# Four graph layers in one kernel: the empty columns of the last tile no longer gathered or scattered, the first table's zero rows filled from a small tile

## The edit

Three edits:

1. `filled(s)` lists the columns of tile s that hold at least one edge: all 8, but 0, 2, 4 and 6 of the last tile. The loops over columns of all gathers and of the scatter run over it. Waits that count finished indirect DMAs of the last tile are lowered by LACK = 64 for each pass (4 columns x 16); in stage k, where that tile is the first of half 0, all counts of half 0 are.
2. In stage k POOL zeroes half 0 of GA before its first gather and waits for it.
3. The zeros for table[0] come from half 0 of XN (128 x 512), read 25 times by a step of 0, and no longer from XD. The destination is then written in runs of 512 elements, 8 rows each.

```diff
+        def filled(s):
+
+            return [j for j in range(8) if s * SE + j % 2 * HW + j // 2 * 128 < E]
+
+        LACK = 16 * (8 - len(filled(NS - 1)))
+
+        def landed(s, k, passes=1):
+
+            return k * 128 * passes - (LACK * passes if isinstance(s, int) and s == NS - 1 else 0)
+
         def gather_ends(pool, s):
             for buf, look in ((GA, src_i), (GB, dst_i)):
-                for j in range(8):
+                for j in filled(s):
...
-                sp.dma_start(table[0][EP:2 * EP, :].rearrange("(p c) f -> p (c f)", p=128), XD[:, :]).then_inc(S("init"), 16)
+                sp.dma_start(table[0][EP:2 * EP, :].rearrange("(s p j) f -> p s (j f)", p=128, j=8),
+                             XN[:, 0:1, :].to_broadcast([128, NS, HW])).then_inc(S("init"), 16)
...
-                pool.memset(XD[:, :], 0.0).then_inc(S("fill"), 1)
+                pool.memset(XN[:, 0, :], 0.0).then_inc(S("fill"), 1)
...
-                for j in range(8):
+                for j in filled(s):
                     pool.indirect_dma_start(GA[:, par, j * D:(j + 1) * D], None, table_k,
...
-                    pe.wait_ge(T("gathered"), k * 256)
+                    pe.wait_ge(T("gathered"), landed(s, k, 2))
...
-                    pe.wait_ge(S1(f"gathered{par}"), k * 128)
+                    pe.wait_ge(S1(f"gathered{par}"), landed(s, k))
...
-                    for j in range(8):
+                    for j in filled(r):
                         pool.indirect_dma_start(out, bass.IndirectOffsetOnAxis(ap=seg_i[:, r * 8 + j:r * 8 + j + 1], axis=0),
...
+                pool.memset(GA[:, 0, :], 0.0).then_inc(S6("pads"), 1)
+                pool.wait_ge(S6("pads"), 1)
                 gather(0)
                 gather(1)
...
-                pool.wait_ge(S6("scattered0"), 128 * (NS // 2 + 1))
+                pool.wait_ge(S6("scattered0"), 128 * (NS // 2 + 1) - LACK)
...
-                    dve, T, s, par, k, "scattered", 0 if isinstance(s, int) and s < 2 else 128 * (k - 1)), unrolled=True)
+                    dve, T, s, par, k, "scattered", 0 if isinstance(s, int) and s < 2 else 128 * (k - 1) - (LACK if par == 0 else 0)), unrolled=True)
...
-                    pe.wait_ge(T("gathered"), k * 128)
+                    pe.wait_ge(T("gathered"), k * 128 - (LACK if par == 0 else 0))
```

More of the change, by code:

```diff
@@ L1110, in sums @@
                     yield 0
-                    pe.wait_ge(T("gathered"), k * 128)
+                    pe.wait_ge(T("gathered"), landed(s, k))
                     transpose4(pe, bank, GA[:, par, :]).then_inc(T("sums_fm"), 1)
@@ L1444, in states @@
                     yield 2
-                    pe.wait_ge(S4(f"gathered{par}"), k * 128)
+                    pe.wait_ge(S4(f"gathered{par}"), landed(s, k))
                     pe.wait_ge(S4(f"read{par}"), k)
```

## What the kernel has to compute

```
x = _layernorm(x + _L0_gnn_ref(x, L0_gnn_proj_cosim, L0_gnn_W_ffn, L0_gnn_b_ffn, src, dst), axis=-1)
x = _layernorm(x + _L1_gnn_ref(x, edge_attr_2, src, dst, ...), axis=-1)
x = _layernorm(x + _L2_gnn_ref(x, edge_index, L2_gnn_W, ...), axis=-1)
x = _layernorm(x + _L3_gnn_ref(x, edge_index, L3_gnn_W1, ...), axis=-1)
```

## The kernel as it stood

| | us |
|---|---|
| runs: median (lowest to highest) | 2699.4 (2697.2 to 2706.0), n = 3 |
| profiled execution | 2703.0 |
| its span, first to last instruction | 2701.2 |
| DVE busy | 1884.7 (70%) |
| POOL busy | 1462.7 (54%) |
| PE busy | 1404.1 (52%) |
| ACT busy | 795.8 (29%) |
| mean granted PE clock | 0.741 of 2.4 GHz |

### One profiled run, no edit

One profiled execution on the slowest core, in us unless ns is written; L12 is line 12 of the kernel. 1 busy time (PEld: TensorE's weight loads), 2 busy tenths in 40 slices (PEclk: granted clock), 3 DMA queues, 4 the chain that ended last, 5 costly groups with the idle time before them and its releaser, 6 DMA issues. The chain is left out here.

```text
span 2701.2 us, 25873 instructions
## 1 busy us (share of the span) xinstructions
PE 1404.1 (52%) x5742; PEld 842.1 (31%) x5742; DVE 1884.7 (70%) x3916; ACT 795.8 (29%) x1636; POOL 1462.7 (54%) x1409
## 2 busy tenths in 40 slices
PE   1443333325666688883665777507777533233332
PEld 1333333322333444441333455303333222111211
DVE  4887777775777599995886999766667665454543
ACT  0332222213455356661211555402222111010100
POOL 7777777737777566640001777500000077777776
PEclk9555655667878799996887999857777776566555
DMA  4433333331112233330011444300000011111010
GB/s 159 122 106 105 105 105 106 110 84 39 48 48 51 74 106 108 105 100 18 34 39 51 125 125 127 99 20 15 25 21 21 26 22 24 24 23 24 22 22 13
DMA packets 118512, 175.58 MB, mean 65 GB/s; under 512 B 36928, under 2 KB 43182, under 8 KB 118324
## 3 DMA queue, kind: packets, MB, share of 16 engines
q1 hardware_dynamic: 72052, 129.98, 14.3%
q0 software_dynamic: 44800, 44.60, 8.8%
q10 hardware_dynamic: 1600, 0.33, 0.1%
HBM read 89.27 MB, written 86.87 MB: 65 GB/s over the span
## 5 line engine op out<-in xcount | busy, mean ns | idle before, releaser
L447 POOL DMA_INDIRECT GA<-table,look_i x600 | 619.0, 1032 | 509.3 <-PEq L1440 230.0
L1596 POOL DMA_INDIRECT GA<-table,look_i x200 | 204.4, 1022 | 476.0 <-PEq L1670 415.4
L453 PE MATMUL P<-ident,GA 128*128 128x128 f32 x500 | 104.3, 345 | 449.2 <-DMA GA<-table,look_i 213.3
L253 POOL DMA_INDIRECT GA<-in_x,src_i x200 | 214.5, 1072 | 79.8 <-issue 71.4
L1604 POOL DMA_INDIRECT out_x<-work,seg_i x200 | 211.4, 1057 | 61.0 <-issue 61.0
L477 PE MATMUL P<-center,work 128*128 128x128 f32 x800 | 148.7, 346 | 179.6 <-DVE work L1662 177.1
L253 POOL DMA_INDIRECT GB<-in_x,dst_i x200 | 201.0, 1005 | 61.0 <-issue 61.0
L453 PEld LDWEIGHTS P<-ident,GA 128*128 128x128 f32 x500 | 70.4, 174 | 478.9 <-DMA GA<-table,look_i 227.7
L495 ACT ACTIVATE work<-P 128x512 f32<-128x512 f32 x100 | 59.7, 597 | 504.8 <-PE P L477 504.7
L596 PE MATMUL P<-center,work 128*128 128x128 f32 x984 | 159.6, 311 | 93.7 <-ACT work L639 68.8
L477 PEld LDWEIGHTS P<-center,work 128*128 128x128 f32 x800 | 134.5, 254 | 205.3 <-issue 117.3
(11 more groups left out here) (320 smaller groups left out, 3457.2 us busy)
## 6 DMA issues: line engine op xcount, KB each, us to landing
table<-work SPq DMA_DIRECT2D x175, 256.0 KB, 2.6
XN<-in_x SPq DMA_DIRECT2D x98, 256.0 KB, 2.7
out_x<-work SPq DMA_DIRECT2D x98, 256.0 KB, 2.3
GA<-table,look_i POOLq DMA_INDIRECT x800
XN<-in_src_pad SPq DMA_DIRECT2D x13, 512.0 KB
cols<-in_dst_pad SPq DMA_DIRECT2D x50, 128.5 KB, 4.8
table<-XD SPq DMA_DIRECT2D x1, 6400.0 KB
src_wide<-in_src_pad SPq DMA_DIRECT2D x12, 512.0 KB, 5.2
```

What stands on the lines that cost most here:

```text
L253: pool.indirect_dma_start(buf[:, s % 2, j * D:(j + 1) * D], None, a["x"], bass.IndirectOffsetOnAxis(ap=look[:, s * 8 + j:s * 8 + j + 1], a ...
L447: pool.indirect_dma_start(GA[:, par, j * D:(j + 1) * D], None, table_k, bass.IndirectOffsetOnAxis(ap=look[:, s * 8 + j:s * 8 + j + 1], axis=0)
L453: ins = pe.transpose(dst[:, q * 128:(q + 1) * 128], src[:, q * 128:(q + 1) * 128], ident[:, :])
L1596: pool.indirect_dma_start(GA[:, par, j * D:(j + 1) * D], None, table[3], bass.IndirectOffsetOnAxis(ap=look_i[:, r * 8 + j:r * 8 + j + 1], ...
```

## Expected

POOL was taken to bound stage k end to end, other stages gaining at their drains. Setup 6.9, a 5.3, c 3.1, d 0, h 3.0 and k 9.8 sum to 28.1 us: 2671.3 us from 2699.4, range 2661 to 2684.

## Measured

Faster: a run takes 1.2% less time than it did.

The changed kernel takes **2668.02 us** (median of five runs, 2664.76 to 2675.32) beside 2702.04 us for the kernel before on the same chip (five runs, 2697.21 to 2706.01). The ratio is 0.9882, with a 95% interval of 0.9864 to 0.99, so the gain is 27 to 37 us. The profiled execution has a span of 2666.2 us, where the one before had 2701.2.

A forecast was written before the change was run, and what follows sets the result against it.

The forecast's parts named there:

- Setup: Before stage a: shorter zeroing frees DVE's clamp and POOL's first gather, so stage a starts sooner, −6.9 us.
- The cover of 1.7 us: Setup: POOL allows stage a at 49.7, SP's fill at 48.0 if it keeps its time; 1.7 us between.
- the fill becomes the gate: Rival in the setup: fill at twice 18.8 us starts stage a 10.0 us late, total 2688 us; chance 0.08.
- The clamp: Setup: DVE's clamp of dst_i is held by POOL's zeroing; released, it takes 0.3 us, first gather near 5.3.
- Stage a: Last tile loses 8 gathers; gain limited to DVE's 5.26 us idle before it, −5.3 us.
- Stage c: Last tile loses four issues, some 5.3 us; gain limited by PE's 3.15 us idle, −3.1 us.
- stage h: Last tile's gathers end sooner, but ACT's copy of XD ends at 1738.74 and limits the gain, −3.0 us.
- drains all: Rival: drains of a, c, h give all issue time, 10.3, 5.3 and 5.3 us, total 2662 us; chance 0.12.
- Stage d: Dropped gathers covered by PE's and ACT's node work: 0 us, at most 5.3 without that cover.
- Stage k: 4 gathers and 4 scatters leave a never-waiting POOL queue, −10.2 us, less 0.4 for the memset: −9.8 us.
- The margin of the second tile's scatter: Stage k: lead of DVE's finished second tile over POOL's scatter shrinks from 6.4 to 1.6 us and holds.
- the prediction's own sign: Stage k: a wait of POOL before the second tile's scatter would prove the margin wrong.

The follow-up runs named there:

- experiment 8: Each partition's 25 fill runs adjacent: on the changed kernel 2674.13 us; on it with early fill, four gathers moved, pads zeroed on DVE, 2669.94 and 2668.72 us.
- Experiment 5: Changed kernel with stages a, c, d and h fetching only one column of the last tile instead of four, stage k unchanged: 2670.72 us, single run.
- experiment 4: Kernel before and changed kernel each run once more, unedited, for a second trace: 2693.7 and 2668.24 us, single runs.
- experiment 6: Changed kernel with the zero fill issued before SP waits for the loads instead of after: 2665.84 us, ratio 0.9876.

## Review

### Why the prediction was right, point by point

**Setup, −6.9 predicted, −6.0 measured.** Clamp and first gather came as worked out. The fill was taken at 20.5 us and took 20.3. What failed is the guess of 1.5 us between its landing and the start of the stage: it is 2.8 us (1.9 of SP's wait for the others, then 0.9). Read the other way, the 9.3 us of the old wait hid this length, since SP was then waiting for POOL. The cover of 1.7 us lost 1.3 by this distance, 1.5 by the longer fill and 0.3 because POOL's own gate came at 49.4 and not 49.7; it was −1.4, so the rival "the fill becomes the gate" came true, in its mildest form: 1.4 us, and not the 10 us of its price.

The Trainium skill, "DMA: Bandwidth & Descriptors", section "Latency and other measured facts", was weighed in the prediction for a pitch of hundreds of KB. By its first pair the fill would have come to 19.4 us, by its last to 39; experiment 8 shows no effect of the distance between a partition's runs here, 20.3 us on the changed kernel at either. The skill's figures are for the pitch from one partition's row to the next, which is another distance than the 256 KB between runs of one partition, so the run neither bears them out nor speaks against them.

**The clamp.** 7.38 us beside the long zeroing of XD, 7.52 beside it with the new form, and 0.27 behind the short one: the clamp was held until the zeroing ended. The Trainium skill, "SBUF — State Buffer", section "Who interferes with whom", says that whoever of DVE (in certain modes) and GpSimd starts first has the shared ports for the whole instruction and the other stands still; the trace agrees, with the end 0.11 us behind.

**Stage a, −5.3 predicted, −5.0 measured.** The reading that DVE's 5.26 us of idle time, and not the 10.3 us of dropped issues, is what there was to win held. Experiment 5 removed three more pairs of gathers and won nothing. **Stage c, −3.1 and −3.5; stage h, −3.0 and −3.1.** The same rule in both. In c a little more than PE's idle time came, and 0.8 us more with one column, so c's cap is soft; the rival "drains all", with 5.3 us in c and h, fell.

**Stage d, 0 and −1.4.** The drain itself did not change (+0.2), as predicted. The 1.4 us come from the head of the stage, 300 us ahead of the dropped gathers; see the last section.

**Stage k, −9.8 predicted, −12.0 measured.** This is the mis-sized term. From the start of the first indirect DMA to the end of the last, the queue took 535.5 to 537.4 us in the four traces with all columns and 523.3 to 525.2 in the four with eight fewer: 11.7 us less, where eight issues at 1.28 us are 10.2. The other 1.5 us are the net of the *remaining* issues becoming shorter and, in two of the four traces, the wait of 0.85 us. Their mean was known to be above the undisturbed length (1.32 to 1.36 against 1.28), and I took the disturbance as given; the last section shows what it is. The memset, taken at 0.4, let the queue start 0.27 us later, but this is no net cost: the first issue is as much shorter, and counts among the 1.5. The last 0.65 us come at the end, from the end of the last issue to the end of the span: 10.75 us in all four traces before and 10.1 in all four after. The prediction has no such term, and its cause wasn't looked for. The margin of the second tile's scatter, put at 1.6 us, is 1.3 in seven traces; in three it is used up and POOL waits (experiment 4). By the prediction's own sign the margin was wrong there. It took POOL's side from rows and DVE's as fixed, and DVE's side was 2.5 us later in the traces in which PE's clock stayed at 0.50.

**The sum.** By the means of the traces 6.0 + 5.0 + 3.5 + 0 + 3.1 + 12.0 is 29.6 us, and 31 with d. The prediction had 28.1, the timed runs 34 with an interval of 27 to 37. So the forecast of 2671.3 is 3.3 us from the measured 2668.0, but that is closer than the account is: the gain was forecast at 28.1 us and measured at 34, and 2.6 us of the difference vanish because the runs of the kernel before that stand beside the result have a higher median (2702.04) than those the forecast started from (2699.4). Every term but stage d's and the 0.65 us at the end of stage k has its mechanism in the traces; that the forecast lies so near to the measured time is in part luck. The spans of the first two traces differ by 35 us, and 4.9 of that stand in the untouched part of stage a, so two single traces don't prove the size of the gain.

### What to carry over

At the drain of a stage the gain of dropped work is the idle time of the *engine that is last in the chain*, read just before it takes the last piece, and not the issue time dropped; only a queue that never waits gives the whole of it. A margin of 1 or 2 us between two engines is not safe when a third one's clock differs from execution to execution. When a wait ends for an engine because another gate opened, the time behind that wait isn't the cost of the barrier; to know the cover of a second gate, look for an execution in which it is last, or move it as experiment 6 does. And before reading a few us out of two traces, look at a second trace of each kernel, stretch by stretch.

### What the runs showed of the chip that I had not expected

**An indirect DMA's issue on POOL is held by a DVE instruction with two inputs in SBUF.** From the changed kernel's stage k, POOL and DVE's scans in order of time:

```profile
2271.61 1.28 DVE L1643 TENSOR_TENSOR_SCAN XS<-MORE,car,XD 64x512 f32<-64x512 uint8 x1
2271.78 1.90 POOL L1607 DMA_INDIRECT GA<-table,look_i  x1 [0.31 <-issue]
2273.11 1.28 DVE L1643 TENSOR_TENSOR_SCAN XS<-MORE,car,XD 64x512 f32<-64x512 uint8 x1
2273.98 1.17 POOL L1607 DMA_INDIRECT GA<-table,look_i  x1 [0.30 <-issue]
2275.45 0.95 POOL L1607 DMA_INDIRECT GA<-table,look_i  x1 [0.30 <-issue]
```
```profile
2186.95 1.28 DVE L1643 TENSOR_TENSOR_SCAN work<-work,top,P 64x512 f32<-64x512 f32 x1
2188.01 0.95 POOL L1607 DMA_INDIRECT GA<-table,look_i  x1 [0.30 <-issue]
2188.45 1.27 DVE L1643 TENSOR_TENSOR_SCAN work<-work,top,P 64x512 f32<-64x512 f32 x1
2189.27 0.95 POOL L1607 DMA_INDIRECT GA<-table,look_i  x1 [0.30 <-issue]
```

The scan of MORE and XD, both in SBUF, ends at 2272.89, the issue at 2273.68; the next scan ends at 2274.39, the next issue at 2275.15. Both issues end some 0.8 us behind the scan, however long ago they began. The scan with P, which is in PSUM, has the same length and holds nothing. Over the changed kernel's first trace, 412 of POOL's 1,372 issues start during a DVE instruction that reads two tiles in SBUF. Of the 259 that start more than 0.3 us ahead of its end, 240 are longer than 1.08 us. Of the 314 that start during one with an input in P, none is, and of the other 646 three are. Single kinds: the scan of MORE and XD in stage k held 45 of the 50 issues that started in it, the product of work and small 14 of 18. In stage k 67 to 72 issues are held in each of the eight traces; what they take beyond the undisturbed 0.95 us (gather) or 0.98 us (scatter) is 25.6 to 27.3 us together in the four with all columns and 24.0 to 25.4 in the four with the columns dropped. The means differ by 1.5 us, the size of what the remaining issues of stage k gave beyond the forecast: POOL's issues fall otherwise against DVE's instructions. It is also why the memset is free: in both kernels a scan of MORE and XD ends 1.61 us after DVE's first memset, and the first gather 0.78 us behind it. That the input in SBUF is the cause rests on these coincidences; no run moved XD or MORE elsewhere. The Trainium skill, "SBUF — State Buffer", section "Who interferes with whom", says that a DVE instruction with two SBUF inputs contends with GpSimd instructions that read SBUF, and also that `tensor_tensor` was seen not to stall DMAs. By the first sentence POOL's issue, which reads its indices, would be held; the trace agrees with that one, and not with the second, since work<-work,bias_row held 22 of the 65 issues that started in it. Some 25 us of a stage that is POOL from end to end are thus the largest sum that I know of in this kernel now.

**PE's clock at the head of stage d.** The windows of 8 us from 16 to 40 us after the stage's start, of the kernel before, then of the changed kernel's second trace (busy us and instructions of PE, PEld, DVE, ACT, POOL, then the granted clock as a share of 2.4 GHz, DMA share, GB/s):

```profile
913.65:921.65 8.00, 6.21 (x40) 4.67 (x39) 5.16 (x11) 2.95 (x7) 6.17 (x7) 0.95 0.28 61
921.65:929.65 8.00, 4.88 (x19) 4.05 (x20) 7.54 (x15) 4.25 (x12) 6.17 (x7) 0.69 0.29 92
929.65:937.65 8.00, 7.51 (x32) 3.63 (x31) 5.44 (x11) 3.36 (x7) 6.17 (x7) 0.88 0.34 92
```
```profile
897.33:905.33 8.00, 6.66 (x30) 5.50 (x30) 4.86 (x9) 2.95 (x7) 6.17 (x7) 0.71 0.22 63
905.33:913.33 8.00, 5.92 (x34) 3.94 (x32) 7.46 (x17) 4.93 (x14) 6.17 (x7) 0.97 0.32 86
913.33:921.33 8.00, 7.10 (x33) 3.40 (x32) 7.73 (x15) 4.01 (x11) 6.17 (x7) 1.00 0.44 121
```

In both the clock is at 0.50 (1.2 GHz) in the stage's first 8 us and at 1.00 (2.4 GHz) from 40 us on. In the first trace it is up sooner, at 0.95, falls back to 0.69 in a window in which PE is busy 4.88 of 8 us, and is full only after the third; in the second trace it comes up later and stays, though PE is busy 5.92 of 8 us in that same window. The third tile is taken 40.3 us into the stage in the first and 38.0 in the second, and this difference stays to the end of the stage: 334.7 and 332.9 us. All four traces with all columns show the first pattern, those of the kernels with dropped columns both, or one between (third tile at 38.0 to 40.6 us). Why the pattern changes wasn't tested; nothing in stage d before its last tile is edited. So the 1.4 us of stage d are no sure part of the change.

**A zero fill of 6.55 MB** took 18.8 us with one run of 50 KB for each partition, and 20.0 to 20.3 us, where SP issues it behind the loads, as 3,200 runs of 2 KB from a source of 512 columns, near or far apart. The 2.6 us of a 256 KB store were no guide: 25 of them one behind another would be 65 us, and inside one transfer the runs are not paid like this.
